# Attention scores in float32 on four 32-row strips of TensorE, in place of bfloat16 parts stacked on 96 rows

### Which function is being tuned?

```
scores = einsum(q, k) * head_dim ** -0.5      # head_dim 8 (local: 4 query groups, 8 key heads) or 16 (16 heads)
probs  = softmax(scores)                      # causal mask in the modulated layers
out    = einsum(probs, v)
```

### Which lines change?

Queries and keys stay float32 and lie in four strips of 32 partitions; a strip holds a head's 8 or 16 rows. A projection is copied by ScalarE straight into the first slots, and the other heads' slots are the same rows shifted by DMA (by 8, 16 and 24 partitions, or by 16). The splitting into bfloat16 parts and their stacking DMAs go. The peaks are one float32 row below each head's rows, put there by one DMA per quad, and a row of ones lies in the keys. A step now covers two strips (two heads) and two key tiles, and its score products and the row products, on the other two strips, alternate. The value products of a key tile, still four heads at once, run two steps later, when the exponentials of both strip pairs are there. LEAD goes from 11 to 7. GpSimd permutes the columns of the projection weights so that heads fall on their strips.

```diff
-POOL_LEVELS = (0, 1)
+LEAD = 7
 SPLIT = 4
-LEVELS = ("rest", "second", "parted")
...
-def head_of_keys(kind, h):
-    return {"local": h % 8, "shared": 0}.get(kind, h)
+def dims_of(l):
+    return 8 if MIXED[l] == "local" else 16
+
+
+def slots(n):
+
+    l, s, g, i = ORDER[n]
+    j = 4 * g + i // 4
+    return j, {"local": j % 2, "shared": 0}.get(MIXED[l], j)
+
+
+def value_head(n, c):
+
+    l, s, g, i = ORDER[n]
+    j = i // 4
+    return {"local": 2 * c + j % 2, "shared": 0}.get(MIXED[l], 4 * c + j)
+
+
+def strips(m):
+
+    r = m % 4
+    return (2 * (r % 2), 2 * (r % 2) + 1), r // 2
+
+
+def pair_of(n):
+
+    l, s, g, i = ORDER[n]
+    pair, hp = divmod(i % 4, 2)
+    first = [first_query(l, s, 2 * pair + e) for e in range(2)]
...
+def products_on(n):
+
+    return [m for m in (n - 2,) if m >= 0 and in_span(n, m) and real(m)]
...
+        q_rows = [q[:, 0:2048].rearrange("p (j t) -> p j t", j=8) for q in q_flat]
+        k_rows = [stacks[:, 2 + i, 0:2048].rearrange("p (j t) -> p j t", j=4) for i in range(2)]
...
+        probs = sb("probs", [P, 2, 4, T])
+        ones_row = sb("ones_row", [4, 4, H])
...
+        peak_row = sb("peak_row", [4 * HT, 2, P])
...
-        def stack(engine, l, s, what, level):
...
-            if kind == "local" and level == 0:
-                engine.wait_ge(*ones_ready.at((l, s, "zeros" if what == "q" else "k")))
-            for r, term in enumerate(TERMS8 if kind == "local" else TERMS16):
-                if term[what == "k"] != level:
-                    continue
-                w = 8 if kind == "local" else 16
-                rows = slice(r * w, (r + 1) * w)
-                src = part[0:rows_in(l, what), n, level, 0:columns_in(l, what)]
-                if what == "k" and kind in ("local", "shared"):
-                    dst = keys_of(l)[rows, 0:8, tokens(s)]
-                elif what == "k":
-                    dst = keys_of(l)[rows, :, tokens(s)]
-                elif kind == "local":
-                    dst = q_pairs[s][rows, :, :]
-                else:
-                    dst = q_alone[s][rows, :, :]
-                sig = pool_stacked if on_pool(s, what, level) else stacked[s][what]
-                engine.dma_start(dst, src).then_inc(*sig.next(l, 16))
-
...
+        def rows_at(l, s, what):
+
...
+        def shifts(l, what):
+
+            if what == "k" and MIXED[l] in ("local", "shared"):
+                return []
...
+                def row_product(b, m, c, t, k0, keys):
+                    l, s, g, i = ORDER[m]
+                    jq, jk = slots(m)
+                    rows = slice(STRIP * c, STRIP * c + dims_of(l))
+                    return nc.tensor.matmul(b.t[:, 0:keys - k0], q_rows[s][rows, jq, t * P:t * P + P],
+                                            keys_of(l)[rows, jk, k0:keys], start=True, stop=not masked_rows(l))
...
+
+                def row_scores(m, u):
+
+                    l, s, g, i = ORDER[m]
+                    if u == 0:
+                        wait_rows(m)
+                    pair, t = strips(m)
+                    b = ring("rows", m, u)
                     b.wait_free(pe)
-                    last = nc.tensor.matmul(b.t[:, 0:keys - k0], queries(l, s, g)[0:STACK, h, t * P:t * P + P],
-                                            keys_of(l)[0:STACK, head_of_keys(kind, h), k0:keys],
-                                            start=True, stop=kind != "modulated")
-                    if l == 5:
-                        last = nc.tensor.matmul(b.t[:, keys - P:keys], ident_b[:, :], causal[:, 0, :],
...
+                def mask_rows(m):
+                    l, s, g, i = ORDER[m]
+                    pair, t = strips(m)
+                    keys = last_key(l, s, t)
+                    for u in range(2):
+                        b = ring("rows", m, u)
...
+                        else:
+                            dst, mask = b.t[:, keys - 2 * P:keys], own_mask[:, 0, :, :].rearrange("p u k -> p (u k)")
+                        nc.tensor.matmul(dst, ident_b[:, :], mask, start=False, stop=True)\
+                            .then_inc(*b.fill(("rows", m, u), "dve"))
+
...
                 def turn_peaks(q):
                     b = ring("peaks", q)
...
+                def wait_scores(n):
                     l, s, g, i = ORDER[n]
+                    if i % 4 == 0:
+                        pe.wait_ge(*peak_in[n // 4 % 2].at(n // 4))
+                        for s2 in halves_seen(l, s):
+                            pe.wait_ge(*ones_in[s2].at(l))
+                    score[pair_of(n)[0]].wait_free(pe)
+
+                def scores(n, e):
+
+                    l, s, g, i = ORDER[n]
+                    jq, jk = slots(n)
+                    hp, tiles_, width = pair_of(n)
+                    kt, q0, at = tiles_[e]
+                    b = score[hp]
+                    for u in range(2):
+                        c = 2 * hp + u
+                        rows = slice(STRIP * c, STRIP * c + dims_of(l) + 1)
+                        last = nc.tensor.matmul(b.t[:, u, at:at + H - q0], keys_of(l)[rows, jk, kt * P:kt * P + P],
+                                                q_rows[s][rows, jq, q0:], start=e == 0, stop=e == 1 and not masked(n))
+                        if e and not masked(n):
+                            last.then_inc(*b.fill(("scores", n), "act", u == 0))
...
+                def values_product(m):
+
+                    l, s, g, i = ORDER[m]
...
-                    bt = b.t[:, :, :].rearrange("p a (b t) -> p (a b) t", b=2)
-                    for c in range(4):
-                        h = 4 * j + c
-                        masked = l == LAST or l == 5 and kt >= HT * s
-                        last = nc.tensor.matmul(
-                            bt[:, c, q0:], keys_of(l)[0:STACK + 3, head_of_keys(kind, h), kt * P:kt * P + P],
-                            queries(l, s, g)[0:STACK + 3, h, q0:], start=True, stop=not masked)
-                        if masked:
-                            mask = causal[:, 1, :] if l == 5 else own_mask[:, 1, kt % 2, :]
-                            last = nc.tensor.matmul(bt[:, c, q0:q0 + P], ident_b[:, :], mask, start=False, stop=True)
-                    last.then_inc(*b.fill(("scores", n), "act"))
...
                         if m is not None:
                             row_scores(m, 0)
                             row_scores(m, 1)
-                    if name in ("step_on", "last_quad"):
-                        n = args[0] - (name == "step_on")
-                        if (name == "last_quad" or in_span(args[0], n)) and real(n):
-                            values_product(n)
+                        if now:
+                            scores(args[0], 1)
+                        if m is not None and masked_rows(ORDER[m][0]):
+                            mask_rows(m)
+                        if now and masked(args[0]):
+                            mask_scores(args[0])
+                    if name == "step_on":
+                        for m in products_on(args[0]):
+                            values_product(m)
+                    if name == "last_quad" and real(args[0]):
+                        values_product(args[0] - 1)
+                        values_product(args[0])
                     if peaks_at(stage) is not None:
                         turn_peaks(peaks_at(stage))
                     if turned_at(stage) is not None:
...
+                def place(l, s, what):
+
+                    if MIXED[l] == "shared":
                         return
                     b = ring("projection", l, s, what)
+                    dst = rows_at(l, s, what)
                     act.wait_ge(*b.filled.at(("proj", l, s, what)))
+                    if MIXED[l] == "latent":
+                        act.wait_ge(*resident.at("all"))
+                        for c in range(DK):
+                            o = (what == "k") * DK + c
+                            last = nc.scalar.activation(dst[:, c, :], by_half(b)[:, c, :], ACT.Identity, bias=lat_db[:, o:o + 1])
+                    else:
+                        last = nc.scalar.activation(dst, by_half(b), ACT.Copy)
                     if elu_input(l, what):
-                        nc.scalar.activation(part[:, n, 0, :], b.t[:, :], ACT.Copy)
-                        nc.scalar.activation(exact[:, s, :], b.t[:, :], ACT.Copy).then_inc(*b.act.next(("proj", l, s, what)))
...
-
-                def second(l, s, what):
-                    i, n, c, p = int(what == "k"), part_of(s, what), columns_in(l, what), rows_in(l, what)
-                    act.wait_ge(*rest_at(l, s, what))
-                    nc.scalar.activation(part[0:p, n, 1, 0:c], rest[0:p, i, 0:c], ACT.Copy)\
-                        .then_inc(*second_part.next((l, s, what)))
+                        last = nc.scalar.activation(exact[:, s, :], b.t[:, :], ACT.Copy)
...
                 def step(n):
                     l, s, g, i = ORDER[n]
-                    q0 = first_query(l, s, i % TT)
```

(190 more changed lines are left out.)

288 lines of the change are left out of this document (92 added, 196 removed).

### What does the profiler show before the change?

The page is one execution under the profiler, slowest core; times in us unless marked ns, Lnnn a source line. Parts: engine busy times, 40 slices in busy tenths (PEclk is TensorE's granted clock), DMA queues, the critical chain, the costliest instruction groups (busy, mean ns, idle before and its releaser), DMA issues.

```text
span 809.5 us, 10562 instructions; the slowest of 8 cores (798.9 to 809.5 us)
## 1 busy us (share of the span) xinstructions
PE 649.0 (80%) x3964; PEld 374.3 (46%) x3964; DVE 422.0 (52%) x809; ACT 283.8 (35%) x449; POOL 165.5 (20%) x235
## 2 busy tenths in 40 slices
PE   4669798229999999966965979998996599844988
PEld 2216587102444448841433556645574144432556
DVE  3977525328988823456872442381222787444312
ACT  2362312003677771120643542044100067610610
POOL 1853703001345100120120131020001111230100
PEclk9857999555999999985997899979687599976999
DMA  8900001550010000084006005000200300144000
GB/s 257 326 10 1 0 1 21 66 59 2 2 56 3 2 2 1 0 162 74 2 2 78 2 2 65 14 2 11 50 0 11 49 2 3 24 53 43 3 1 13
DMA packets 25714, 29.86 MB, mean 37 GB/s; under 512 B 6216, under 2 KB 22088, under 8 KB 24896
## 3 DMA queue, kind: packets, MB, share of 16 engines
q1 hardware_dynamic: 24592, 26.70, 17.3%
q0 software_dynamic: 1072, 2.49, 1.9%
HBM read 14.68 MB, written 0.26 MB: 18 GB/s over the span
## 4 chain that ended last, share of the span: by engine, by line
PE 64%; DVE 14%; DMA 7%; SPq 4%; issue 4%; ACT 4%; POOL 2%; DVEq 0%; ACTq 0%; POOLq 0%
PE score L636 16%; PE pv L831 10%; PE score L807 9%; PE row L756 8%; PE row L636 7%; DVE peaks L1185 7%; DMA stacks<-part 6%; PE row L903 6%; SPq L617 4%; DVE exact L1275 2%; PE score L913 1%; PE row L842 1%; PE row L643 1%; PE score L978 1%; POOL stacks L1535 1%
## 5 line engine op out<-in xcount | busy, mean ns | idle before, releaser
L1185 DVE TENSOR_REDUCE peaks<-row 128x1 f32<-128x512 f32 (+3 forms) x352 | 201.8, 624 | 98.7 <-PE row L756 58.9
L1404 ACT ACTIVATE probs<-score 128x1024 f32<-128x1024 f32 (+1 forms) x168 | 165.2, 983 | 81.2 <-PE score L807 58.2
L756 PE MATMUL row<-stacks 96*128 96x512 bf16 (+3 forms) x352 | 124.8, 422 | 59.9 <-DMA stacks<-part 56.0
L636 PE MATMUL score<-nT,wide 128*128 128x256 f32 x432 | 111.3, 414 | 7.9 <-issue 4.9
L807 PE MATMUL score<-stacks 99*128 99x256 bf16 (+1 forms) x672 | 110.2, 281 | 1.6 <-DMA stacks<-peak_part 0.8
L831 PE MATMUL pv<-probs,values 128*17 128x256 f32 (+1 forms) x1344 | 103.7, 381 | 6.5 <-ACT oT L1425 5.1
L636 PEld LDWEIGHTS score<-nT,wide 128*128 128x128 f32 x432 | 86.9, 207 | 29.2 <-issue 17.3
L807 PEld LDWEIGHTS score<-stacks 99*128 99x128 bf16 x672 | 59.9, 101 | 56.9 <-issue 47.0
L756 PEld LDWEIGHTS row<-stacks 96*128 96x128 bf16 x352 | 36.1, 105 | 101.0 <-issue 49.3
L1535 POOL TENSOR_TENSOR peak_rest<-peak_rest,peak_part 8x128 f32<-8x128 f32 x44 | 18.3, 417 | 309.0 <-ACT peak_rest L1417 308.9
L1241 DVE SCALAR_TENSOR_TENSOR silu_g<-silu_g,score 128x512 f32<-128x512 f32 x28 | 19.3, 688 | 100.6 <-ACT silu_g L1434 100.6
(11 more groups left out here) (173 smaller groups left out, 767.5 us busy)
## 6 DMA issues: line engine op xcount, KB each, us to landing
stacks<-part SPq DMA_DIRECT2D x81, 128.0 KB
stacks<-peak_part SPq DMA_DIRECT2D x132, 2.0 KB
stacks<-in_ff_ug SPq DMA_DIRECT2D x1, 2048.0 KB, 10.4
stacks<-part POOLq DMA_DIRECT2D x15, 128.0 KB, 5.7
probs<-in_ff_scale SPq DMA_DIRECT2D x1, 1024.0 KB, 12.3
stacks<-in_ff_down SPq DMA_DIRECT2D x1, 1024.0 KB, 15.6
wide<-in_mod_in SPq DMA_DIRECT2D x1, 1024.0 KB, 13.0
wide<-in_mod_up SPq DMA_DIRECT2D x1, 1024.0 KB, 15.3
```

What stands on the lines that cost most here:

```text
L636: last = nc.tensor.matmul(dst, w, v, start=i == 0, stop=i == len(pairs) - 1)
L756: last = nc.tensor.matmul(b.t[:, 0:keys - k0], queries(l, s, g)[0:STACK, h, t * P:t * P + P], keys_of(l)[0:STACK, head_of_keys(kind, h), k ...
L1185: ins = nc.vector.tensor_reduce(peaks[:, m // 4 % 2, h % 4, t:t + 1], b.t[:, 0:keys], AX.X, ALU.max, negate=True)
L1404: nc.scalar.activation(probs[:, n % 2, :, q0:], b.t[:, :, :].rearrange("p a (b t) -> p (a b) t", b=2)[:, :, q0:], ACT.Exp, scale=(8.0 if M ...
```

### How long did it take before?

| | |
|---|---|
| time, median of 3 runs | 815.67 us (815.31 to 815.8) |
| span of the profiled execution, slowest core | 809.5 us (cores: 798.9 to 809.5) |
| TensorE busy | 649.0 us (80%) |
| VectorE busy | 422.0 us (52%) |
| ScalarE busy | 283.8 us (35%) |
| GpSimd busy | 165.5 us (20%) |
| VectorE row peaks | 352 instructions, 201.8 us |
| TensorE row products | 352 instructions, 124.8 us |
| TensorE score products | 672 instructions, 110.2 us |
| TensorE value products | 1344 records, 103.7 us |

### Did it help?

New time over old: 1.245, so slower.

The changed kernel takes 1023.9 us (1013.9 to 1040.1, four runs) against 815.7. The ratio is 1.245 (95% interval 1.234 to 1.256), taken from the two runs in which neither half of the chip was slowed, 1013.9 and 1018.4 us, mean 1016.1. The slowest core's span went from 809.5 to 1012.1 us.

The account below looks back on a forecast made before the run. The prediction took TensorE to set the pace in steady steps and the stacking of parts to bound the five span starts. Its sum was 815.7 - 60 + 5 + 15, about 776 us, with a range of 730 to 825 us.

Parts of the forecast that it names:

- scores and row products cost 0.9 to 1.1 us, as much as before: In each new step, if row strips overlap as column strips do, these products take 0.9 to 1.1 us, against 0.98 before.
- 5 us lost over 168 steps: Attention steps: with TensorE's cost about unchanged and VectorE's two row peaks just under that pace, 5 us lost in all.
- the strongest way to slower: Steps: float32 weight loads don't overlap, or strips only by half; 2.0 us or more a step, about 850 us; slower overall 0.20.
- just under that pace: In each step, VectorE's two row peaks, 1.29 us in all, take slightly less than TensorE's step.
- 60 us gained at the starts of the spans: At five span starts, removing most of the stacking DMAs and their issuing, about 81 us of the chain, gains 60 us.
- 15 us of waits for the peaks: With shorter LEAD, scores wait for turned peaks, perhaps 0.3 us in each of 44 quads: 15 us lost, an estimate.

### Why was the prediction wrong?

The main cause is TensorE's granted clock. The new row and score products use 8, 9, 16 or 17 rows in each of four 32-row strips, where the old ones used 96 and 99 rows of the array, and with so few rows in use the clock stayed at 1.2 of 2.4 GHz in most of the attention steps, though TensorE was busy without a pause (0.50 from 230 to 240 us, where the kernel before was granted 1.00). Such steps take 3.00 us in place of 1.53, and the attention spans 514.1 us in place of 293.1: 221.0 us lost, against 18.4 gained elsewhere. Two runs show it from both sides. The old kernel with its products cut to 16 rows, still bfloat16 and one at a time, fell to clock 0.50 and took 1049.0 us. The new kernel with all 32 rows of every strip contracted, otherwise the same instructions but for a wait for the rows of ones and a small scale in the exponential, returned to clock 1.00 in its steps and took 866.8 us; its attention spans came to 350.7 us. The rows are not the whole rule: in two stretches of the changed kernel, 548 to 577 and 855 to 877 us, steps on 16 and 17 rows ran at 1.00 behind dense products, and why they kept it is open. A burst of dense products ahead of each span did not do it: it lifted the clock to 0.92, and the local steps behind it were back at 0.50 within 10 us.

**Failed: "scores and row products cost 0.9 to 1.1 us, as much as before", so 5 us lost over 168 steps.** This was right in cycles: at half clock they take 2.02 us (247.57 to 249.59), and with 32 rows and full clock 1.07 us (249.95 to 251.02). What was wrong is the clock, which the prediction carried over from the old steps without asking what the engine had to do to be granted it. The spans lost 221.0 us in place of 5. Of these, 163.4 went with 32 rows (514.1 to 350.7), 24.8 more when the row peaks were shortened as well (to 325.9), and 32.8 were left: a step of 1.63 us for 1.53 and what comes once per quad, not taken apart.

**Failed: the strongest way to slower.** It named weight loads or strips that don't overlap, 2.0 us a step, and about 850 us. The strips overlap (1.07 us at full clock, as forecast); no lost overlap was needed.

**Failed, and hidden by the clock: VectorE's row peaks, 1.29 us a step, sit "just under that pace".** Both row products of a step now end together and late, so VectorE begins late, and at full clock the next step's second row product waits for it to free one of three banks, with half of the scores behind it: some steps take 1.97 us in place of 1.63. Cutting the peaks to 64 columns, on top of the 32 rows, took the time from 866.8 to 827.3 us. So at full clock, too, this form does not give 776 us: with 32 rows (and an added wait for the rows of ones) it took 866.8, where the kernel before took 829.1 beside it.

**Mis-sized: 60 us gained at the starts of the spans.** All that lies outside the steps came to 18.4 us gained. The wait for the stacks is gone, but new things took its place. In the chain ahead of the latent span (start us, us, what):

```profile
431.81 3.18 DMA wide<-in_sh_rot
435.04 1.10 POOL stacks L1516
436.89 1.10 POOL stacks L1516
438.83 0.70 POOL rstd L1516
```

GpSimd permutes weights of the later shared attention there; it waits for their DMA and does so ahead of the layernorm step that the latent layer needs, about 7 us of chain (431.8 to 438.8). Ahead of these the chain holds another 5.0 us (426.8 to 431.8) in which SyncE issues the fetches one behind the other, eight of them for a table that the kernel before fetched in one. The row products ahead of the steps run at half clock, but so did those of the kernel before (0.50 from 180 to 190 us), so that is no new cost. The parts of the remaining shortfall were not separated.

**Mis-sized: 15 us of waits for the peaks.** The estimate was 0.3 us in each of 44 quads, which is 13. The score products waited 0.2 us in all for that DMA in the changed kernel, and 0.4 us with 32 rows at full clock; the shorter lead was enough.

### What carries over to other kernels?

Before pricing a TensorE stage at the clock that the old stage had, ask how much of the array the new products fill: a repacking that leaves the cycles alone can still halve the clock, and then everything on the engine in that stage doubles, also what the change never touched. Look for the unchanged instruction whose duration moved (here the value products, 103.7 to 156.2 us); it tells clock from work at once. And when products are made to overlap, see when the reader of their results now gets to start: two that end together hand over a buffer later than two in a row.

### What did the runs show of the hardware?

In the local span the granted clock went with the rows in use, not with the busy time: 0.50 with TensorE busy in all of 230 to 240 us on 8 and 9 rows a strip, 1.00 with 32 rows a strip and the same instructions, 0.50 again with 16 rows in the old kernel's bfloat16 products. A dense stretch lifted it (0.82 and 1.00 from 216 to 220 us) and the strip steps that followed gave it back (0.54 from 220 to 222 us). It was not the rows alone: from 560 to 570 us the changed kernel's steps on 16 and 17 rows, with short row products, were granted 1.00. The Trainium skill ("TensorE: Matmul & The Clock Gate", Part 1, "What's actually happening") says that the gate is set by how busy the engine has been; these runs differ, as an engine busy by its records stayed at half clock, and the measurement decides.

Float32 products on four row strips do overlap well: a step's four score products of 256 columns and two row products of 512 took 1.07 us at full clock. In the kernel before, 32 records of dense float32 products with 256 columns took 6.91 us at full clock (110.58 to 117.49 us), 0.43 us for a product of two records. The step's six products are eight such units (a row product counts as two), which in a row would be 3.45 us, so the strips gave 3.2 times. The Trainium skill ("TensorE: Matmul & The Clock Gate", Part 3, "Measured speedup vs the span model") has 3.07 times for four row tiles of 32 rows and 512 columns; the trace comes close, with 3.2.
